# Last attention stage: transposes placed ahead of product blocks, and the row moments' chains cut into eight parts

**Profile.** One profiled execution on the slowest core, in us unless ns is written; L12 is line 12 of the kernel. 1 busy time (PEld: TensorE's weight loads), 2 busy tenths in 40 slices (PEclk: granted clock), 3 DMA queues, 4 the chain that ended last, 5 costly groups with the idle time before them and its releaser, 6 DMA issues.

```text
span 1731.1 us, 24170 instructions
## 1 busy us (share of the span) xinstructions
PE 1487.6 (86%) x8146; PEld 712.6 (41%) x8146; DVE 1210.2 (70%) x2090; ACT 748.2 (43%) x1348; POOL 552.1 (32%) x528
## 2 busy tenths in 40 slices
PE   3378787881899999379999999999899999999998
PEld 1144444541555655213323233223444445444544
DVE  6897666537788898599888787865655564565555
ACT  4554444122445554337767777773222222212221
POOL 2423222200566666584000000001332332333322
PEclk7588898996899999679999999999999999999999
DMA  4311212113456654464200202127000000000000
GB/s 150 100 61 52 63 63 63 38 37 113 136 187 188 187 181 154 132 165 81 49 15 12 52 0 48 32 39 133 1 0 0 24 0 0 24 0 0 24 12 12
DMA packets 114811, 113.79 MB, mean 66 GB/s; under 512 B 59416, under 2 KB 87320, under 8 KB 114720
## 3 DMA queue, kind: packets, MB, share of 16 engines
q1 hardware_dynamic: 106448, 89.64, 19.2%
q0 software_dynamic: 5680, 18.62, 3.8%
q10 hardware_dynamic: 2592, 4.39, 0.7%
HBM read 59.26 MB, written 31.20 MB: 52 GB/s over the span
## 4 chain that ended last, share of the span: by engine, by line
PE 68%; DVE 17%; issue 6%; ACT 4%; DMA 3%; POOL 2%; SPq 1%; DVEq 0%; ACTq 0%; POOLq 0%
PE PS L2149 17%; PE PS L938 12%; PE PS L2172 9%; PE PS L953 8%; PE PS L1598 6%; PE PS L1587 5%; PE PS L1575 4%; DVE WORK L1734 3%; PE PS L2162 2%; ACT BIG L1493 1%; PE PS L928 1%; PE PS L946 1%; DMA WORK<-in_L_ffn_sw_dram 1%; DVE WORK L656 1%; DVE WORK L181 1%
## 5 line engine op out<-in xcount | busy, mean ns | idle before, releaser
L1734 DVE TENSOR_REDUCE WORK<-PS 128x2 f32<-128x1024 f32 x256 | 304.4, 1218 | 59.9 <-PE PS L1575 53.3
L2149 PE MATMUL PS<-BIG 128*128 128x512 f16 x1536 | 340.1, 382 | 3.5 <-issue 2.1
L1493 ACT ACTIVATE BIG<-PS 128x512 f32<-128x512 f32 x512 | 278.2, 599 | 92.0 <-PE PS L1587 86.5
L2149 PEld LDWEIGHTS PS<-BIG 128*128 128x128 f16 x1536 | 151.0, 98 | 183.9 <-issue 6.8
L1575 PE MATMUL PS<-BIG 128*128 128x512 f16 x512 | 186.6, 395 | 22.7 <-DVE WORK L1734 12.8
L1587 PE MATMUL PS<-BIG 128*128 128x512 f16 x512 | 195.0, 388 | 4.8 <-ACT BIG L1493 1.2
L938 PE MATMUL PS<-BIG,WORK 128*128 (+1 forms) x1128 | 180.1, 317 | 14.6 <-DVE WORK L973 9.6
L2172 PE MATMUL PS<-BIG 128*128 128x512 f16 x768 | 173.8, 379 | 1.8 <-DVE BIG L2244 1.8
L2075 ACT ACTIVATE WORK<-PS 128x512 f32<-128x512 f32 x64 | 38.1, 597 | 299.1 <-PE PS L2149 299.1
L938 PEld LDWEIGHTS PS<-BIG,WORK 128*128 128x128 f16 x1128 | 109.6, 99 | 79.6 <-issue 22.4
L1598 PE MATMUL PS<-BIG 128*32 128x512 f32 x1024 | 136.5, 605 | 6.4 <-ACT BIG L1493 2.4
(11 more groups left out here) (253 smaller groups left out, 2240.3 us busy)
## 6 DMA issues: line engine op xcount, KB each, us to landing
wdq_scratch<-WORK SPq DMA_DIRECT2D x48, 256.0 KB, 2.3
WORK<-in_L_ffn_w_dram SPq DMA_DIRECT2D x32, 352.0 KB, 3.5
y_scratch<-WORK SPq DMA_DIRECT2D x39, 256.0 KB, 2.0
BIG<-BIG SPq DMA_DIRECT2D x96, 64.0 KB, 2.3
X<-in_x_dram SPq DMA_DIRECT2D x4, 1024.0 KB, 9.1
WORK<-in_L_ffn_w_dram SPq DMA_DIRECT2D x16, 256.0 KB, 2.7
WORK<-in_L_ffn_gate_w_dram SPq DMA_DIRECT2D x16, 256.0 KB, 3.3
WORK<-in_L_ffn_up_w_dram SPq DMA_DIRECT2D x16, 256.0 KB, 3.2
```

The costliest lines, as they stand in the source:

```text
L1493: nc.scalar.activation(PB[:, tp, 2 * h + j, :], src, ACT.Exp, scale=SOFT_SCALE).then_inc(exp_ok, 1)
L1734: v.tensor_reduce(MXU[:, g % 2, c:c + 2], APAIR[h % 2], AX_X, ALU.max, negate=True).then_inc(max_ok, 1)
L2149: ins = nc.tensor.matmul(bank[b], fxT[:, p, a, k * P:(k + 1) * P], w[:, c, l, k, :], start=(i == 0), stop=(i == 3 * KD - 1))
```

**Timings so far.**

- median of 3 runs: 1727.37 us (1724.05 to 1732.05)
- profiled execution: 1732.87 us
- its span, first to last instruction: 1731.1 us
- busy: PE, DVE, ACT, POOL: 1487.6, 1210.2, 748.2, 552.1 us
- mean granted TensorE clock: 0.933 of full

**Reference program.**

```
x = x + tanh(g_xattn[0]) * _L0_xattn_ref(ctx_512, _layernorm(x), Wq, Wk, gamma_raw)
x = x + tanh(g_ffn[0])   * _L0_ffn_ref(_layernorm(x), ...)      # 8 experts, 2 per row, and a shared one
x = x + tanh(g_xattn[1]) * _L1_xattn_ref(_layernorm(x), ctx_512, ctx_512)
x = x + tanh(g_ffn[1])   * _L1_ffn_ref(_layernorm(x), ...)      # block-quantised linear layers
```

```
scores = jnp.einsum('bkgsd,bktd->bkgst', qh, kh) / scale
weights = jax.nn.softmax(scores, axis=-1)
out = jnp.einsum('bkgst,bktd->bkgsd', weights, vh)
```

**Patch.** Three things move and one is cut up; the arithmetic is the same.

1. PE: `t_max` goes from behind slot (0,3) and its PV to ahead of that slot's products. `t_out` goes from behind slot (1,2) to ahead of slot (1,1). `t_ctx` and `t_q` go from behind slot (1,3) and its PV to ahead of that slot's last b product.
2. ACT: `out_copy` goes from behind the exponentials of (1,0) to behind those of (0,3), right after `maxima`, and so waits there for the PV of (0,3). DVE: `out_add` goes from (1,2) to (1,1).
3. DVE: the two calls of `moments` for tiles 4 to 7 and 8 to 15 become eight parts each, one behind the maximum of each slot of group 0 (tiles 4 to 7) and of group 7 (tiles 8 to 15) of batch 0: the aggregates; the start value (three operations); and three times a square part (two) and a step part (one). The statistics of tiles 8 to 15 are taken two to a group, in (0,3) and (1,3) of groups 1 to 4.

```diff
+        def rsqrt_parts(link, var, y, n):
+            a, b = NEWT[:, 0, 0:n], NEWT[:, 1, 0:n]
+            v = nc.vector
+            def seed():
+                link(v.tensor_scalar(a, var, LN_EPS, None, ALU.add))
+                link(v.tensor_scalar(y.bitcast(I32), a.bitcast(I32), -0.5, 1597463007.0, ALU.mult, ALU.add))
+                link(v.tensor_scalar(a, a, -0.5, None, ALU.mult))
+            def square():
+                link(v.tensor_tensor(b, y, y, ALU.mult))
+                link(v.tensor_tensor(b, b, a, ALU.mult))
+            def step():
+                link(v.scalar_tensor_tensor(y, b, 1.5, y, ALU.add, ALU.mult))
+            return [seed] + [square, step] * 3
@@ c_scalar, batch
-                            if tp == 1 and h == 0 and not (first and g == 0):
+                            if tp == 0 and h == 3 and not (first and g == 0):
                                 out_copy(b, g - 1)
@@ c_tensor, batch
+                            if (tp, h) == (0, 3) and not (last and g == G - 1):
+                                t_max(b, g, u + 1, (g + 1) % 2)
+                            if (tp, h) == (1, 1) and not (first and g == 0):
+                                t_out(b, g - 1)
                             if h % 2 == 0:
@@
                                 ahead_a(0)
                                 b_slot(n, g, tp, h, 0, last and g >= G - 2)
                                 ahead_a(1)
+                                if tp == 1 and h == 3 and not last:
+                                    if g == 0:
+                                        t_ctx(b, b + 1)
+                                    if 1 <= g <= R:
+                                        t_q(b, b + 1, g - 1)
                                 b_slot(n, g, tp, h, 1, last and g >= G - 2)
@@
-                            if tp == 0 and h == 3 and not (last and g == G - 1):
-                                t_max(b, g, u + 1, (g + 1) % 2)
-                            if tp == 1 and h == 2 and not (first and g == 0):
-                                t_out(b, g - 1)
-                            if tp == 1 and h == 3 and not last:
-                                if g == 0:
-                                    t_ctx(b, b + 1)
-                                if 1 <= g <= R:
-                                    t_q(b, b + 1, g - 1)
@@ c_vector
+            def moments_part(a, b, i):
+                if i == 0:
+                    aggregate(a, b)
+                else:
+                    rsqrt_parts(link, MV[:, a:b, 1], RSTD[:, a:b], b - a)[i - 1]()
@@ c_vector, batch
-                            if first and g > 0 and (tp, h) == (0, 3):
-                                combine_stats(2 * R + g - 1)
-                            if first and (g, tp, h) == (G - 1, 1, 1):
-                                combine_stats(TT - 1)
-                            if first and (g, tp, h) == (G - 1, 1, 3):
-                                moments(2 * R, TT)
+                            if first and (g, tp, h) in STATS_AT:
+                                combine_stats(2 * R + STATS_AT.index((g, tp, h)))
+                            if first and g == 0:
+                                moments_part(R, 2 * R, tp * HG + h)
+                            if first and g == G - 1:
+                                moments_part(2 * R, TT, tp * HG + h)
@@
-                            if tp == 1 and h == 2 and not (first and g == 0):
+                            if tp == 1 and h == 1 and not (first and g == 0):
                                 out_add(b, g - 1)
@@
-            moments(R, 2 * R)
+            STATS_AT = [(g, *at) for g in range(1, 5) for at in ((0, 3), (1, 3))]
             batch(0, True, False)
```

More of the change, by code:

```diff
@@ L1688, in combine, with aggregate @@
                 combine_stats(t)
-            def moments(a, b):
+            def aggregate(a, b):
                 dve.wait_ge(row_st, b)
@@ L1698, in moments @@
                         link.n += 1
+            def moments(a, b):
+                aggregate(a, b)
                 rsqrt(link, MV[:, a:b, 1], RSTD[:, a:b], b - a)
+            def moments_part(a, b, i):
+                if i == 0:
+                    aggregate(a, b)
+                else:
+                    rsqrt_parts(link, MV[:, a:b, 1], RSTD[:, a:b], b - a)[i - 1]()
             for t in range(R):
```

**Forecast.** PE and its short waits were taken to pace the attention stage. Start 3.8, batches 7.1, 6.4, 6.1 and 3.6 sum to 27.0 us, subtracted from the median 1727.37 for 1700.4; range 1692 to 1716.

**After the run.** The kernel now needs 1.3% less time.

| | before | after |
|---|---|---|
| median | 1728.62 us (1724.05 to 1732.05, 4 runs) | 1707.57 us (1703.69 to 1709.23, 4 runs) |
| profiled span | 1731.1 us | 1707.4 us |
| attention stage | 433.70 us | 409.33 us |

The ratio of the times is 0.9871, 95% interval 0.9843 to 0.9900: 21 us faster (17 to 27 by the interval), with 27.0 forecast. It takes the first 747 us, which vary by some us from execution to execution, out of the comparison, and gives 24.4 us gained. A second profile of the changed kernel gives 408.11 us, 25.6 gained.

A forecast was written before the change was run, and what follows sets the result against it.

The forecast's parts named there:

- rival B: Group 0 of batch 0: POOL holds most parts, start gains nothing or costs up to 6; 1704 to 1710 us; chance 0.10.
- rival A: Each group: the margins of 0.07 and 0.01 us are absent, PE waits anew for ACT; 1710 us; chance 0.18.
- The gaps of a group: Attention groups: PE's waits close, period 13.26 to 12.4 us with a query turn, 12.57 to 11.94 without in the last batch.
- The start: First chain, ahead of batch 0, moves beside group 0 in eight parts: 5.1 us less 1.3 for slowed parts, gain 3.8.
- the price for POOL: Group 0 of batch 0: first chain's parts held by POOL's adds, taken as 1.3 us; bounds none to 11.4.
- The statistics: Groups 1 to 4 of batch 0: two statistics each bring DVE to 12.6 us, so 0.5 gained each instead of 0.85.
- The second chain: End of batch 0, spread over group 7: two intervals up to batch 1 take 24.6 for 29.3 us, gain 4.7.
- the DMA wait: PE's wait behind SP's 24 DMA issues between two maxima grows to about 0.9 us in batch 0, 0.2 in batches 1 and 2.
- The stall for the first head group in batch 1: At 951.22 us, 1.32 us for the next batch's first head group DMAs, hanging on the maxima copy; 1.0 stays.
- The batch starts: Starts of batches 1 and 2: DVE is full with four statistics, aggregates and a norm; 0.6 us gained, not 0.85.
- Rival C: All groups: each closed gap opens at the next bank, only the bursts pay, 3.8 + 4.7; 1719 us; chance 0.09.
- rival D: ACT's early output copy waits for late PV reports, delaying exponentials in all 31 groups; slower, 1741 us; chance 0.05.

The follow-up runs named there:

- turns only: Changed kernel with both chains and the statistics in their old places; median 1710.54 us, ratio 0.9881 to the kernel before, stage 411.93 us.

**Why the prediction was right, and where its terms were off.**

The time lies in the range. By itself it doesn't pick the forecast: 1707.57 is 0.6 us beyond the forecast's own band (1694 to 1707), inside that of rival B (1704 to 1710) and 2.4 from rival A's 1710. The intervals decide it. The sum was 27.0, and the stage gained 24.4 in one profile and 25.6 in the other, both inside the 17 to 27 us that the times give. Part by part, in stage time (maxima turns compared after allowing for the 1.95 us by which the turn itself stands earlier: 2.06 ahead of (1,0) for 0.11):

| part | forecast | measured | second profile |
|---|---|---|---|
| start, to group 2 of batch 0 | 3.8 + 0.4 + 0.5 | 2.1 | 3.5 |
| groups 2 to 5 of batch 0 | 1.5 | 2.4 | 2.4 |
| group 5 of batch 0 to batch 1 | 0.0 + 4.7 | 3.8 | 4.2 |
| batch 1 | 6.4 | 6.3 | 5.7 |
| batch 2 | 6.1 | 5.9 | 5.9 |
| batch 3 | 3.6 | 3.9 | 3.9 |

- **The gaps of a group.** Right, to 0.03 us: 12.39 for 12.41 and 11.97 for 11.94. All three gaps closed, and the order laid out by hand holds to 0.04 us. Rival A didn't come: neither of the two waits that it needs (for the output turn at 994.75, for b(0,1,0) at 1001.53) shows, and the thin margins (0.07 and 0.01) were enough. As I read it, a wait of ACT for PV (0.24) ends with PV itself, so that PE and ACT then move together.
- **The start**, the term that was mis-sized most: 4.7 forecast, 2.1 and 3.5 measured. The first maximum came 5.03 us nearer to the maxima turn (4.41 in the second profile), 5.1 forecast. What failed is the price for POOL: I had taken 1.3 us, and the small operations lost 3.4 and 2.2. Four had been held in the burst; of the spread ones six and five were held over 0.25 us. My reading, which no run isolates, is that a held part ends with the POOL instruction, and the next maximum then gives POOL time to start another. In the first profile PE's lower clock came on top. Rival B's mechanism thus took a good part of the term, far from its own loss of 6.3, and the sign that there would be no PE gap near 760 was missed: PE waited 1.16 us for DVE ahead of 763.35 and 0.76 ahead of 764.93.
- **The statistics.** I took DVE to set groups 1 to 4 of batch 0 at 12.65. Three of the four are 12.35, also against the 12.6 given as a sign. A statistic takes 0.60 from its start to the next one's (785.43 to 786.03, its row says 0.68) and not 0.7, and its wait and that of the low half fall together.
- **The second chain.** Forecast 4.7 with the turns' share and bounds of 3.5 to 5.5, measured 3.2 for the two intervals (29.25 to 26.08) and 3.55 in the second profile, so under or just at the lower bound. The likely reasons are that PE's waits in the burst's place were partly the same ones that the turns remove, and that one interval has the DMA wait. That wait was forecast at 0.9 and is 0.90 and 0.54; the closeness of the first is luck. The stall for the first head group in batch 1 (1.0 forecast) is gone altogether, the interval being 12.01; in its place 0.58 (1.04 in the second profile) are lost one group on. The sum of batch 1 hides this exchange.
- **The batch starts.** Two intervals of batch 1 take 26.08 for 27.42, 1.3 gained with 1.45 forecast. I take DVE to stay the bound there; no run tests it, and the earlier maxima turn only shifts which interval shows it (12.39, then 13.69).
- **Rival C** is refuted by turns only, where closing the gaps gives 21.8 us; rival D by ACT's row at 994.01, which starts 0.08 us after PV's modelled end at 993.93.

**What to carry to other kernels.**

A short operation that several engines pass on (transpose, copy, use) belongs ahead of the long product that would be late anyway: its own time then fills the wait that it used to cause. Whatever shares a buffer in turn must move together; the output copy left behind cost more than all the moved turns had won (33.4 us for 21.8), and the output turn as much (21.8), while the maxima turn cost 10.4 and the query turn 4.5. And before small VectorE operations are spread over a stretch, look at what GpSimd does in it: each may wait for the end of a GpSimd instruction, however small it is. Where such a wait hangs on how two engines happen to fall together, profile the same kernel twice before a cost is named: here it was 3.1 us in one profile and 1.0 in the next.

**What was not expected of the hardware.**

Operations on 4 elements per partition take 0.15 us, and up to 1.27 us beside GpSimd's adds, among them plain scalar operations on integers with one input (760.56). The statistic of a 512-wide row, also from SBUF, was never held: its rows say 0.68 us throughout. Four fp32 transposes cost 0.43 us between fp16 blocks (the output turn of the changed kernel 0.47, 994.75 to 995.22) and 0.49 behind the value products; nothing in the runs says why.
